# Two first products of an expert in a row in the second layer

### What is the reference?

```python
def _L1_ffn_ref(x, shared_w1, shared_w2, experts_w1, experts_w2, gate_w):
    ...
    shared = jnp.einsum('td,dh->th', x_flat, shared_w1.T)
    shared = jnp.einsum('th,hd->td', jax.nn.silu(shared), shared_w2.T)
    ...
    h = jnp.einsum('td,ehd->teh', x_flat, experts_w1)        # 8 experts, hidden 512
    expert_out = jnp.einsum('teh,edh->ted', jax.nn.silu(h), experts_w2)
    selected = jnp.einsum('ted,te->td', expert_out, gates)
    return (shared + selected).reshape(B, S, D)
```

### What does the change do?

For an even `j` both `h1` steps of an expert, `j` and `j + 1`, are put into the list one behind the other, followed at once by the split of the weights of the expert after next, which used to come after `h1` `j + 1`. All other steps keep their order among themselves.

```diff
@@ -251,10 +251,9 @@
     sums = []
     for p in range(2):
         for j in range(pairs + (1 - p)):
-            if j < pairs:
-                s.append(("h1", p, j))
-            if j < pairs and j % 2:
-
+            if j < pairs and j % 2 == 0:
+
+                s += [("h1", p, j), ("h1", p, j + 1)]
                 e = turn1("y1", p, j // 2) + 2
                 if e < 2 * NF:
                     s.append(("f1", e // NF, e % NF))
```

### What does the profiler show before the change?

The page is one execution under the profiler, slowest core; times in us unless marked ns, Lnnn a source line. Parts: engine busy times, 40 slices in busy tenths (PEclk is TensorE's granted clock), DMA queues, the critical chain, the costliest instruction groups (busy, mean ns, idle before and its releaser), DMA issues. The chain is left out here.

```text
span 310.3 us, 7544 instructions; the slowest of 8 cores (307.1 to 310.3 us)
## 1 busy us (share of the span) xinstructions
PE 278.5 (90%) x2848; PEld 226.9 (73%) x2848; DVE 181.3 (58%) x441; ACT 135.1 (44%) x329; POOL 122.9 (40%) x193
## 2 busy tenths in 40 slices
PE   6899899999988589869999998889979979999995
PEld 5433574558867477758888986768868879899994
DVE  4463666677657977244342167844965575567563
ACT  2434827358682113765223204374557333434330
POOL 7239747743747335337600000552222242423320
PEclk9999989999999999999998799999999999999999
DMA  6930000000000000000000004960000000000000
GB/s 132 315 133 0 3 1 0 3 0 3 2 0 2 0 4 3 2 2 2 2 2 2 0 2 108 299 204 2 2 1 3 0 2 0 19 2 2 1 2 17
DMA packets 3074, 9.95 MB, mean 32 GB/s; under 512 B 224, under 2 KB 1760, under 8 KB 2784
## 3 DMA queue, kind: packets, MB, share of 16 engines
q1 hardware_dynamic: 3040, 9.48, 10.6%
HBM read 9.22 MB, written 0.26 MB: 31 GB/s over the span
## 5 line engine op out<-in xcount | busy, mean ns | idle before, releaser
L1544 PE MATMUL bank<-experts,hid 128*128 128x128 f32 (+1 forms) x416 | 51.2, 287 | 4.7 <-issue 2.6
L1544 PEld LDWEIGHTS bank<-experts,hid 128*128 128x128 f32 (+1 forms) x416 | 46.8, 196 | 7.8 <-issue 6.2
L1544 PE MATMUL bank<-x_parts,F_parts 128*128 128x256 f32 (+1 forms) x270 | 51.9, 325 | 0.7 <-POOL F_parts L830 0.7
L1544 PEld LDWEIGHTS bank<-x_parts,F_parts 128*128 128x128 f32 x270 | 36.8, 189 | 6.6 <-issue 3.8
L890 POOL CAST F_parts<-mix_chain 128x512 fp32r<-128x512 f32 x12 | 7.3, 611 | 77.6 <-DMA mix_chain<-in_F 40.8
L1122 ACT ACTIVATE act<-bank 128x512 f32<-128x512 f32 x36 | 21.6, 614 | 29.4 <-PE bank L1544 29.0
L1544 PE MATMUL bank<-ra,bk 64*128 64x128 f32 (+1 forms) x292 | 21.3, 280 | 8.5 <-ACT A_layer L944 3.5
L1544 PEld LDWEIGHTS bank<-ra,bk 64*128 64x128 f32 x292 | 18.3, 186 | 10.2 <-issue 8.0
L1494 DVE SCALAR_TENSOR_TENSOR hid<-act,bank 128x512 f32<-128x512 f32 x36 | 24.4, 680 | 1.9 <-ACT act L1122 1.7
L1115 ACT ACTIVATE bk<-bank,neg_max 128x128 f32<-128x128 f32 x64 | 17.4, 383 | 15.9 <-DVE neg_max L1476 15.9
L930 ACT ACTIVATE mix_chain<-bank 128x128 f32<-128x128 f32 (+1 forms) x25 | 8.1, 341 | 28.9 <-PE bank L1544 28.9
(11 more groups left out here) (236 smaller groups left out, 580.0 us busy)
## 6 DMA issues: line engine op xcount, KB each, us to landing
experts<-in_W SPq DMA_DIRECT2D x3, 768.0 KB, 13.6
experts<-in_F SPq DMA_DIRECT2D x1, 2304.0 KB, 11.6
mix_chain<-in_F SPq DMA_DIRECT2D x1, 1024.0 KB, 8.9
pack_proj<-in_pack_proj SPq DMA_DIRECT2D x1, 804.0 KB, 9.9
xd_inv<-in_F SPq DMA_DIRECT2D x1, 768.0 KB, 7.5
x_tile<-in_x SPq DMA_DIRECT2D x2, 256.0 KB, 4.1
mix_chain<-in_F SPq DMA_DIRECT2D x1, 512.0 KB, 4.8
pack_mix<-in_pack_mix SPq DMA_DIRECT2D x1, 485.0 KB, 7.6
```

Source lines behind the costliest of these rows:

```text
L1544: return pe.matmul(dst, lhsT, rhs, start=start, stop=stop, skip_group_check=onto)
```

### How long did it take before?

| what | value |
|---|---|
| median of 3 runs | 311.1 us |
| profiled execution: its time, span of its slowest core | 312.04 us, 310.3 us |
| spans of the 8 cores | 307.1 to 310.3 us |
| TensorE busy | 278.5 us (90%) |
| VectorE busy | 181.3 us (58%) |
| ScalarE busy | 135.1 us (44%) |
| GpSimd busy | 122.9 us (40%) |

### Did it help?

Run time went up by 1.4%.

| what | before | after |
|---|---|---|
| median | 312.71 us (5 runs) | 317.06 us (5 runs) |
| ratio to before, 95% interval | | 1.0139 [1.0110, 1.0168] |
| profiled execution: its time, span of its slowest core | 312.04, 310.3 us | 317.06, 315.3 us |
| spans of the 8 cores | 307.1 to 310.3 us | 308.2 to 315.3 us |
| TensorE busy, slowest core | 278.5 us | 282.8 us |

The change makes the kernel 1.4% slower, 4.3 us; 0.8 us was predicted, and the time lies outside the range.

A forecast was written before the change was run, and what follows sets the result against it. It took TensorE as the limit in the second layer, with VectorE setting the pace at one earlier wait. 0.8 at the start plus 0.2, less 0.2 better covered, gave plus 0.8 us: 311.9 us, range 310.2 to 313.6.

The forecast's parts named there:

- in the second layer TensorE is the limit: Second layer, where attention is over: TensorE is busy 10.00 of 10 us and its order stays what it was.
- The two terms of 0.2 us that cancelled each other: Turn to the second pass: perhaps 0.2 us lost to a shared bank; against it, 0.2 of small waits covered better.
- the start loses 0.8 us without first product 1 as cover: Before the second transpose group: first product 1 moves ahead of the scores, its cover is lost, plus 0.8 us idle TensorE.
- the wait of 0.96 us ahead of second product 2 stays and gives nothing back: Second product at 226.99: VectorE sets the pace in an unchanged order, so its 0.96 us wait only shifts.
- the splits on GpSimd get more time and were never late: Splits of the next weights on GpSimd: they get more time and were never late; no cost was given.
- The named way to a slower end: Twelve pairs, three banks: a stall of 0.35 us in each would give 316; slower by over 1% had chance 0.07.

### Why was the prediction wrong?

The measured cause, in one sentence: taking the first products in pairs makes TensorE wait longer in two places, 1.82 us instead of 0.96 us ahead of second product 2 of the first pass, and 1.94 us instead of 1.26 us in sum over the waits around the first transposes, and TensorE's clock falls to 1.2 GHz, in seven of eight cores at the first of these places and in one core for 10 us behind the other, so that the kernel takes 4.3 us more (ratio 1.0139). In core 0 it is 2.68 us up to first product 8: 1.38 ahead of second product 2 and 1.30, the clock, behind it. In the slowest core, where the clock fell at the start, it is 5.9 us.

- The step that in the second layer TensorE is the limit, and that without attention nothing changes, was right: from first product 8 to the last second product a core took 74.30 us before and 74.13 us after. The two terms of 0.2 us that cancelled each other lie in this stretch too, and nothing larger shows there.
- The step that the start loses 0.8 us without first product 1 as cover was right in place and size: a wait of 0.70 us appeared before the first transposes, and second product 1 started 18.90 us behind the first first product instead of 18.17. What the term lacked was the clock: with the pairs kept and only the weight split of expert 5 held back the ratio was still 1.0075 [1.0042, 1.0108], and with three more warm-up products in the wait at the start besides, on another chip, 0.9994 [0.9969, 1.0020].
- The step that the wait of 0.96 us ahead of second product 2 stays and gives nothing back, since VectorE's order does not change, is the one that failed. The order did not change, but the length of operations did, in both directions. Two normalization operations went from 0.60 to 1.78 us in all eight cores, because GpSimd's weight split now started ahead of them. An earlier split met VectorE's routing before the change and after it, but another part of it: two multiplications of 128x16 went from 1.25 to 0.26 us, and one of 128x2 from 0.57 to 0.94, so that VectorE was through with the routing 0.52 us sooner, counted from second product 1. In core 0 the delay ahead of second product 2 is 0.73 of the start, less 0.52, plus 1.18, which is 1.39 where 1.38 was measured. Holding back only the split of expert 5 brought back 0.60 us of normalization, a wait of 0.64 us and no half clock, and the stretch from the first first product to the ninth took 29.84 us against 29.64 before. Moving only first product 7 ahead of its attention step, in the kernel before, gave 1.68 us of normalization, a wait of 2.08 us, and a ratio of 1.0099 [1.0066, 1.0131].
- The step that the splits on GpSimd get more time and were never late was true, and beside the point: being early costs nothing only where nothing on the path is met. The two rows of the routing and the second normalization operation in core 0, before and then after:

```profile
218.25 0.57 DVE L1180 TENSOR_TENSOR top_w<-top_w,top_exp 128x2 f32<-128x2 f32 x1
219.03 1.25 DVE L1189 TENSOR_TENSOR hot<-hot,top_w 128x16 f32<-128x16 f32 x2
224.37 0.34 DVE L1150 TENSOR_SCALAR A_layer<-x_tile,moments,rstd 128x128 f32<-128x128 f32 x1
```

```profile
218.95 0.94 DVE L1179 TENSOR_TENSOR top_w<-top_w,top_exp 128x2 f32<-128x2 f32 x1
220.09 0.26 DVE L1188 TENSOR_TENSOR hot<-hot,top_w 128x16 f32<-128x16 f32 x2
224.53 1.43 DVE L1149 TENSOR_SCALAR A_layer<-x_tile,moments,rstd 128x128 f32<-128x128 f32 x1
```

  The operation that lengthened ended 0.09 us behind GpSimd's subtraction. The cast did not do this: the first of the two `tensor_scalar` operations ran beside it in 0.43 us (0.35 before). The Trainium skill, in "SBUF — State Buffer", section "Who interferes with whom", says that VectorE and GpSimd share a pair of SBUF ports, that some VectorE operations (copies, `tensor_scalar`) can take that pair for a whole instruction, and that the engine that comes second is blocked until the first is done. The traces agree only in part: the VectorE operation lasts until the subtraction is over, but its record starts first (224.53 against 224.61), and who held the ports is not shown.
- The named way to a slower end, a stall of every pair on the three banks (316 us), gave a time close to the measured one by a mechanism that did not happen: twelve matmuls of a pair ran through in 1.67 to 1.70 us at full clock.
- The clock was in no term. Filling the wait ahead of second product 2 with products of no use kept the full clock there in all eight cores. A wait of 1.75 us made by two useless reductions on VectorE, with the old order, lowered it in two of eight cores, and there cost 1.7 and 1.4 us beside the 0.7 us of the delay. The Trainium skill, in "TensorE: Matmul & The Clock Gate", section "HAM oscillation — how this bites in real kernels", describes a kernel in which each wait for data is followed by a start at half clock, so that a wait costs more than its own length. The traces here agree in kind: 1.30 us in core 0 and 2.3 us in cores 5 and 6 at a wait that had grown by about 0.86 us.

Open: why a wait of 1.75 us lowers the clock in two cores and one of 1.82 us in seven, while another of 1.67 us, further on in the first pass, lowered it in no core of the kernel before or of the two kernels made from it; and where the long core spans of the unprofiled runs lost their time, since only their spans and mean clocks are known. That it is the start rests on two kernels that removed the wait of 0.70 us there, and in which no core span of 313 us or more was left; they ran on another chip than the kernel that kept it.

### What carries over to other kernels?

When a step is moved, follow also what it releases on engines that are off the path: a split on GpSimd that started 0.26 us ahead of two VectorE operations, instead of 0.45 us behind their start, lengthened them by 1.2 us. Add up TensorE's waits that lie close together before and after a change; filling 0.7 us of them with products of no use was worth about 0.8% here, in two comparisons on different chips. On a kernel whose slowest core counts, an event in one of eight cores is enough, so read all cores, not only the slowest of one run.

### What did the runs show of the hardware?

- Two `tensor_scalar` operations of 128x128 in fp32 took 0.60 us on VectorE with GpSimd's split held back, and 1.78 us beside a cast and a subtraction of 128x512 on GpSimd, whose own times stayed at 0.61 and 1.26 us. Beside the cast alone one of them took 0.43 us, beside the subtraction 1.43 us.
- TensorE's clock fell to half at a wait of 1.82 us in seven of eight cores, of 2.08 us in seven and of 1.74 to 1.76 us in two, and did not at 0.95 to 0.98 us in any, nor at one of 1.51 to 1.68 us further on in any core of the kernel before or of the two kernels made from it; once it had fallen, core 0 was back at 2.4 GHz after 3.4 us, core 6 after 6.7 us and core 4, at the start, only after 10 us.
- In the profiled execution of the changed kernel the four cores of one die show a granted clock of 0.81 from 306 to 310 us. It is 0.3 us of core 4's span (74.62 us from `h1` 8 to the last `y1`, 74.31 before); no run was made to explain it.
